# A float32 attention block on one core: other tables of side work in the TensorE stream

## The diff under test

The tables `plain`, `values`, `norm`, `tokens`, `next` and `proj` are replaced by others with the same totals of every kind; `rows` and `end` stay. With them come other slots for the statistics, their means and the normalisation of tokens, for the denominators and their reciprocals, for the cast of the output, and another set of slots in which ScalarE empties the banks ahead of its exponentials (`LATE`). No function changes. Each pair is (ahead of the value products, behind them).

```diff
@@ -25,111 +25,111 @@
 
 WORK = {
     "plain": (
-        ((("qn", 0, 5),), (("qn", 0, 1), ("mt", 1, 1))),
-        ((), (("row", 0, 1),)),
-        ((), (("qn", 0, 1), ("row", 0, 1), ("qn", 1, 1))),
-        ((), (("row", 0, 1),)),
-        ((), (("row", 0, 2), ("qn", 1, 2))),
+        ((("qn", 0, 5),), ()),
+        ((), (("mt", 1, 1), ("qn", 0, 2), ("row", 0, 1))),
+        ((), ()),
+        ((), (("qn", 0, 1), ("qn", 1, 1), ("row", 0, 1))),
+        ((), (("row", 0, 2),)),
+        ((), ()),
+        ((("row", 0, 1), ("qn", 1, 1)), (("row", 0, 1),)),
         ((("row", 0, 1),), (("qn", 0, 4), ("row", 0, 2))),
-        ((), (("row", 0, 1),)),
-        ((), (("row", 0, 2), ("qn", 1, 1))),
-        ((), (("mt", 0, 1),)),
-        ((("qn", 0, 1),), (("row", 0, 1),)),
-        ((), (("row", 0, 1),)),
-        ((), ()),
-        ((("row", 0, 1),), (("row", 0, 1),)),
-        ((), (("qn", 1, 8), ("row", 0, 1))),
-        ((), ()),
+        ((), ()),
+        ((("mt", 0, 1), ("row", 0, 1)), ()),
+        ((), ()),
+        ((("row", 0, 2),), ()),
+        ((), (("row", 0, 2),)),
+        ((), (("qn", 1, 10),)),
+        ((("row", 0, 2),), ()),
         ((), ()),
     ),
     "values": (
-        ((("v", 0, 17),), (("row", 0, 2), ("v", 1, 7))),
-        ((), (("v", 1, 1), ("mt", 1, 1))),
-        ((), (("v", 1, 8), ("row", 0, 2), ("v", 0, 6))),
-        ((("v", 0, 1), ("row", 0, 1)), (("v", 1, 2),)),
-        ((("v", 1, 2),), (("v", 1, 3),)),
-        ((("v", 1, 1), ("row", 0, 2)), (("qn", 0, 6),)),
-        ((), (("row", 0, 2), ("qn", 1, 3))),
-        ((), (("mt", 0, 1), ("qn", 0, 2))),
-        ((), (("qn", 1, 2), ("row", 0, 2))),
-        ((), ()),
-        ((("row", 0, 2),), ()),
-        ((("qn", 0, 4),), (("row", 0, 1),)),
+        ((("v", 0, 13),), ()),
+        ((), (("row", 0, 1), ("mt", 1, 1), ("v", 0, 10))),
+        ((("row", 0, 2),), (("v", 1, 2),)),
+        ((), (("row", 0, 1),)),
+        ((), (("v", 0, 1), ("row", 0, 2))),
+        ((("v", 1, 22), ("row", 0, 1)), (("qn", 0, 2),)),
+        ((("row", 0, 1),), (("row", 0, 1),)),
+        ((), (("qn", 1, 1), ("qn", 0, 4))),
+        ((), ()),
+        ((("row", 0, 2), ("qn", 1, 2)), (("mt", 0, 1), ("qn", 0, 5), ("qn", 1, 1))),
         ((), (("row", 0, 2),)),
-        ((), (("qn", 1, 7),)),
-        ((), ()),
+        ((), ()),
+        ((), (("row", 0, 2), ("qn", 0, 1))),
+        ((), (("qn", 1, 8),)),
+        ((), (("row", 0, 1),)),
         ((), ()),
     ),
     "norm": (
-        ((("qn", 0, 6),), (("row", 0, 2),)),
-        ((), (("qn", 0, 1), ("mt", 1, 1))),
-        ((("row", 0, 2),), (("qn", 0, 1),)),
-        ((), (("row", 0, 2),)),
-        ((), (("row", 0, 1),)),
-        ((("row", 0, 1),), ()),
-        ((), (("qn", 0, 2), ("mean", 0, 1))),
-        ((("row", 0, 1),), (("var", 0, 1),)),
-        ((("row", 0, 2),), (("qn", 0, 1), ("mt", 0, 1))),
-        ((), (("qn", 1, 1), ("qn", 0, 1))),
-        ((), (("row", 0, 2), ("qn", 1, 1))),
-        ((), (("row", 0, 2),)),
-        ((), (("qn", 1, 6),)),
-        ((), (("row", 0, 1),)),
-        ((("qn", 1, 3),), (("qn", 1, 1),)),
+        ((("qn", 0, 6),), ()),
+        ((("row", 0, 2),), ()),
+        ((("mt", 1, 1),), (("row", 0, 2),)),
+        ((), (("row", 0, 1),)),
+        ((("row", 0, 1),), (("qn", 0, 1),)),
+        ((), (("row", 0, 1),)),
+        ((), (("row", 0, 2), ("mean", 0, 1), ("qn", 0, 3))),
+        ((("row", 0, 1),), (("row", 0, 1), ("var", 0, 1))),
+        ((), (("mt", 0, 1),)),
+        ((), (("qn", 0, 1),)),
+        ((), (("row", 0, 1),)),
+        ((("qn", 1, 2),), (("qn", 0, 1), ("row", 0, 2))),
+        ((), (("qn", 1, 1),)),
+        ((("qn", 1, 1),), (("row", 0, 1), ("qn", 1, 2))),
+        ((("row", 0, 1),), (("qn", 1, 6),)),
         ((), ()),
     ),
     "tokens": (
-        ((("row", 0, 1),), (("row", 0, 1),)),
-        ((), (("xt", 0, 4), ("row", 0, 1))),
+        ((("xt", 0, 4),), (("xt", 1, 4), ("row", 0, 1))),
+        ((("mt", 1, 1),), ()),
+        ((), (("xt", 2, 4), ("row", 0, 2), ("xt", 3, 4))),
+        ((), ()),
+        ((), ()),
+        ((("row", 0, 1),), ()),
+        ((("row", 0, 1),), ()),
+        ((), (("mean", 1, 1), ("row", 0, 2))),
         ((), (("row", 0, 2),)),
-        ((("xt", 1, 4), ("mt", 1, 1)), (("row", 0, 2), ("xt", 2, 4))),
-        ((), ()),
-        ((), (("row", 0, 2), ("xt", 3, 4))),
-        ((), ()),
-        ((), (("row", 0, 1),)),
-        ((("row", 0, 1),), ()),
-        ((), (("mt", 0, 1), ("mean", 1, 1))),
-        ((("row", 0, 1),), (("var", 1, 1),)),
+        ((), (("var", 1, 1), ("row", 0, 2))),
+        ((), (("row", 0, 1), ("mt", 0, 1))),
+        ((("row", 0, 2),), ()),
+        ((), ()),
+        ((("xt", 4, 4),), ()),
         ((), (("row", 0, 2),)),
-        ((), ()),
-        ((("row", 0, 2),), ()),
-        ((), (("xt", 4, 4),)),
         ((), ()),
     ),
     "next": (
         ((("xt", 5, 4),), ()),
-        ((("mt", 1, 1),), (("xt", 6, 4),)),
+        ((), (("xt", 6, 4),)),
+        ((("mt", 1, 1),), (("qk", 0, 12),)),
         ((), (("xt", 7, 4),)),
-        ((), (("qk", 0, 12),)),
-        ((("v", 0, 22),), ()),
-        ((), (("v", 0, 2), ("row", 0, 2))),
-        ((), (("row", 0, 1), ("qk", 1, 12), ("v", 1, 14))),
-        ((), (("v", 1, 10), ("row", 0, 1))),
-        ((("v", 2, 4), ("row", 0, 2)), (("v", 2, 5), ("v", 3, 10))),
-        ((("row", 0, 2), ("v", 2, 2)), (("row", 0, 1), ("v", 2, 13), ("v", 3, 11))),
-        ((("row", 0, 1), ("v", 3, 3)), (("qn", 0, 1), ("row", 0, 2))),
-        ((), (("mt", 0, 1), ("qn", 0, 4))),
-        ((("qn", 0, 2),), (("qn", 0, 5), ("row", 0, 2), ("qn", 1, 3))),
-        ((), (("qn", 1, 9), ("row", 0, 1))),
-        ((), (("row", 0, 1),)),
+        ((), ()),
+        ((), (("v", 0, 24), ("row", 0, 1), ("qk", 1, 3))),
+        ((("qk", 1, 5),), (("qk", 1, 4), ("row", 0, 1))),
+        ((("v", 1, 24),), (("row", 0, 2), ("v", 2, 9))),
+        ((("v", 2, 1), ("row", 0, 2)), (("v", 2, 10), ("v", 3, 6))),
+        ((), (("v", 2, 4), ("v", 3, 7), ("row", 0, 2))),
+        ((("v", 3, 11),), (("mt", 0, 1),)),
+        ((("row", 0, 2), ("qn", 0, 7)), (("qn", 0, 1), ("qn", 1, 2), ("row", 0, 2))),
+        ((), (("qn", 0, 1), ("row", 0, 2))),
+        ((), (("qn", 0, 3), ("qn", 1, 10))),
+        ((), (("row", 0, 2),)),
         ((), ()),
     ),
     "proj": (
-        ((), (("row", 0, 1),)),
+        ((), ()),
+        ((("mt", 1, 1),), (("row", 0, 2),)),
         ((), (("row", 0, 2),)),
-        ((), (("mt", 1, 1),)),
-        ((("row", 0, 1),), (("row", 0, 1),)),
-        ((("row", 0, 1),), (("proj", 0, 12), ("row", 0, 2))),
+        ((), (("row", 0, 2), ("proj", 0, 12))),
         ((), (("row", 0, 2), ("proj", 1, 12))),
-        ((), (("proj", 2, 12), ("row", 0, 1))),
-        ((), (("row", 0, 1),)),
-        ((("proj", 3, 12),), ()),
-        ((("row", 0, 1),), (("proj", 4, 12),)),
-        ((), (("proj", 5, 12),)),
-        ((), (("proj", 6, 12), ("mt", 0, 1))),
-        ((), (("proj", 7, 12),)),
-        ((), (("qn", 0, 12), ("qn", 1, 12), ("row", 0, 2))),
-        ((), (("row", 0, 1),)),
+        ((), (("row", 0, 1),)),
+        ((("mt", 0, 1),), (("proj", 2, 12),)),
+        ((), (("proj", 3, 12), ("row", 0, 2))),
+        ((), ()),
+        ((("proj", 4, 12),), (("row", 0, 1),)),
+        ((), (("row", 0, 1), ("proj", 5, 12))),
+        ((("row", 0, 1),), (("proj", 6, 12),)),
+        ((("row", 0, 1),), (("proj", 7, 12),)),
+        ((), (("qn", 0, 12), ("qn", 1, 10))),
+        ((("row", 0, 1), ("qn", 1, 2)), ()),
         ((), ()),
     ),
     "rows": (
@@ -172,15 +172,15 @@
 
 TAKE_QN = 13
 
-STAT_SLOTS = ((0, 3, 3, 4), (7, 7, 8, 8))
-
-MEAN_SLOTS = (5, 8)
-
-NORM_SLOTS = ((12, 12, 14, 14), (12, 12, 13, 15))
-
-DEN_SLOTS = (7, 0)
-
-INV_SLOTS = (9, 1)
+STAT_SLOTS = ((1, 4, 4, 5), (3, 3, 5, 7))
+
+MEAN_SLOTS = (6, 7)
+
+NORM_SLOTS = ((13, 15, 15, 15), (11, 12, 14, 15))
+
+DEN_SLOTS = (9, 1)
+
+INV_SLOTS = (10, 2)
 
 ROWS_SLOTS = (12, 4)
 
@@ -188,14 +188,14 @@
 
 END_DEN, END_INV, END_ROWS, END_OUT = (8, 0), (10, 3), (10, 4), (12, 5)
 END_BIAS = (9, 11)
-EARLY_ROWS, EARLY_OUT = (12, 4), (13, 5)
+EARLY_ROWS, EARLY_OUT = (12, 3), (13, 4)
 
 
 PROJ_SLOTS = tuple(slot for slot, sides in enumerate(WORK["proj"]) for kind, a, n in sides[0] + sides[1] if kind == "proj" and n == 12)
-CAST_SLOTS = (0, 2, 3, 4, 5, 6, 8, 9)
+CAST_SLOTS = (0, 1, 2, 3, 4, 6, 7, 9)
 SPLIT_SLOTS = tuple(slot + 1 for slot in CAST_SLOTS)
 
-LATE = {"plain": (2, 3, 5, 8, 9, 10, 12, 14), "tokens": (2, 4, 5, 6, 7, 8, 9, 11, 12, 13), "next": (0, 1, 2, 4, 6, 7, 8, 10, 11, 13, 14), "proj": (1, 4, 5, 6, 8, 9, 10, 14), "values": (1, 2, 4, 6, 7, 8, 10, 11, 12, 14), "norm": (1, 2, 5, 6, 7, 8, 9, 10, 11, 14)}
+LATE = {"plain": (0, 1, 2, 3, 4, 6, 7, 8, 9, 13, 14), "tokens": (1, 2, 3, 7, 8, 11, 14), "next": (0, 1, 3, 6, 7, 8, 9, 10, 11, 12, 14, 15), "proj": (4, 5, 7, 8, 12, 14), "values": (2, 3, 5, 6, 8, 9, 10, 13, 14), "norm": (0, 1, 4, 7, 8, 9, 10, 12, 15)}
 
 
 def step_kind(h, has_next, proj):
```

(23 more changed lines are left out.)

## The program it belongs to

```python
def ref(x, Wq, Wk, Wv, Wproj, bproj):          # x: (16, 512, 32, 32), group-normalised, then read as (B, 1024, 512)
    q = einsum('btc,hcd->bhtd', xs, Wq)        # 8 heads of 64; k and v likewise
    scores = einsum('bhtd,bhsd->bhts', q, k) * scale
    att = softmax(scores, axis=-1)
    out = einsum('bhts,bhsd->bhtd', att, v)
    out = out.transpose(0, 2, 1, 3).reshape(B, T, -1) @ Wproj + bproj
    return reshape(out, (B, C, H, W))
# x = x + ref(_gn(x), ...)   with _gn: 32 groups, mean and variance over each
```

## The kernel as it stood

| what | value |
|---|---|
| time, median of 3 runs | 4464.39 us (4460.46 to 4466.83) |
| profiled execution: its own time / span of its trace | 4464.95 us / 4463.1 us |
| TensorE (PE) busy | 4421.6 us, 99% of the span |
| ScalarE (ACT) busy | 2995.6 us, 67% |
| GpSimd (POOL) busy | 2862.6 us, 64% |
| VectorE (DVE) busy | 2615.5 us, 59% |
| packets of the main DMA queue, share of the 16 DMA engines | 16.3% |

### Its profile

The page is one execution under the profiler, slowest core; times in us unless marked ns, Lnnn a source line. Parts: engine busy times, 40 slices in busy tenths (PEclk is TensorE's granted clock), DMA queues, the critical chain, the costliest instruction groups (busy, mean ns, idle before and its releaser), DMA issues.

```text
span 4463.1 us, 61817 instructions
## 1 busy us (share of the span) xinstructions
PE 4421.6 (99%) x20864; PEld 3610.2 (81%) x20864; DVE 2615.5 (59%) x5063; ACT 2995.6 (67%) x5644; POOL 2862.6 (64%) x2227
## 2 busy tenths in 40 slices
PE   8999999999999999999999999999999999999999
PEld 7888888887888888888888888878888888888886
DVE  6665656656565565656656566465664656646554
ACT  5766757667576675766757567575775757757576
POOL 5666656666666566665666656666666666566566
PEclk9999999999999999999999999999999999999999
DMA  2111111111112111111121111211111111121101
GB/s 77 38 53 48 37 59 36 55 46 38 59 34 60 42 37 59 39 59 41 34 60 40 60 39 32 60 40 62 38 33 59 48 59 33 36 65 39 59 25 56
DMA packets 156826, 211.42 MB, mean 47 GB/s; under 512 B 56545, under 2 KB 57569, under 8 KB 156513
## 3 DMA queue, kind: packets, MB, share of 16 engines
q1 hardware_dynamic: 156512, 207.47, 16.3%
HBM read 105.12 MB, written 34.08 MB: 31 GB/s over the span
## 4 chain that ended last, share of the span: by engine, by line
PE 92%; DVE 3%; ACT 2%; POOL 1%; issue 1%; DMA 1%; SPq 0%; DVEq 0%; POOLq 0%; ACTq 0%
PE bank L663 15%; PE bank L715 10%; PE bank L881 10%; PE bank L708 10%; PE bank L709 10%; PE bank L883 10%; PE bank L882 10%; PE bank L675 8%; PE bank L693 8%; DVE xs L1073 1%; PE bank L681 1%; POOL prob_l L1294 1%; DVE smax L1106 1%; ACT prob_h L899 1%; PE bank L700 1%
## 5 line engine op out<-in xcount | busy, mean ns | idle before, releaser
L1294 POOL TENSOR_TENSOR prob_l<-prob,prob_h 128x512 fp32r<-128x512 f32 x1660 | 2142.2, 1294 | 1415.4 <-ACT prob_h L899 1381.5
L1106 DVE TENSOR_REDUCE smax<-bank 128x1 f32<-128x512 f32 x2048 | 1346.5, 684 | 843.9 <-PE bank L715 832.8
L899 ACT ACTIVATE prob<-bank 128x512 f32<-128x512 f32 x2048 | 1231.2, 601 | 675.2 <-PE bank L709 577.4
L899 ACT ACTIVATE prob_h<-bank 128x512 fp32r<-128x512 f32 x2048 | 1230.6, 601 | 394.0 <-PE bank L883 304.5
L708 PE MATMUL bank<-q_hh,k_hl 128*128 128x512 f32 x2048 | 830.0, 405 | 0.0
L881 PE MATMUL bank<-prob_h,vh 128*128 128x512 f32 x2048 | 816.0, 398 | 6.9 <-ACT acc L1018 4.4
L709 PE MATMUL bank<-q_lm,k_h 65*128 65x512 f32 x2048 | 811.6, 396 | 0.0
L882 PE MATMUL bank<-prob_h,vl 128*128 128x512 f32 x2048 | 806.5, 394 | 0.0
L883 PE MATMUL bank<-prob_l,vh 128*128 128x512 f32 x2048 | 806.0, 394 | 0.0
L715 PE MATMUL bank<-k_hl,q_hh 128*128 128x512 f32 x2048 | 709.0, 396 | 4.7 <-DVE smax L1106 4.5
L1043 DVE TENSOR_TENSOR prob_l<-prob,prob_h 128x512 fp32r<-128x512 f32 x388 | 315.6, 813 | 300.1 <-ACT prob_h L899 299.9
(11 more groups left out here) (83 smaller groups left out, 5052.6 us busy)
## 6 DMA issues: line engine op xcount, KB each, us to landing
xs<-in_x SPq DMA_DIRECT2D x252, 256.0 KB, 2.9
q_hh<-q_hh SPq DMA_DIRECT2D x256, 128.0 KB, 2.2
k_hl<-k_h SPq DMA_DIRECT2D x256, 128.0 KB, 2.3
inv_b<-inv_dram SPq DMA_DIRECT2D x256, 128.0 KB, 2.8
out_x<-xs SPq DMA_DIRECT2D x128, 256.0 KB, 2.0
q_lm<-q_lm SPq DMA_DIRECT2D x256, 2.0 KB
den<-acc SPq DMA_DIRECT2D x256, 2.0 KB, 1.7
inv_dram<-inv SPq DMA_DIRECT2D x256, 2.0 KB, 1.4
```

Of the source, the lines that this page charges most:

```text
L899: return nc.scalar.activation(out, ps[ST + bank][:, :], ACT.Exp, scale=SCALE)
L1106: nc.vector.tensor_reduce(smax[:, 2 * t + half:2 * t + half + 1], ps[SM + turn][:, :], AX.X, ALU.max).then_inc(rows_used, 1)
L1294: nc.gpsimd.tensor_tensor(prob_l[:, r3, :], prob[:, ring2, :], prob_h[:, r3, :].bitcast(F32), ALU.subtract).then_inc(prob_l_pool, 1)
```

## Expected

TensorE was taken to bound the kernel, with unchanged matmuls, so only waits could change. The sum was 4464 - 8 (accumulator wait) - 3 (hidden waits) + 3 (empty slots) = 4456 us, between 4436 and 4475 us.

## Measured

Change in run time: -0.24%.

The changed kernel takes 4455.78 us (median of 12 runs, 4445.89 to 4456.21) against 4465.26 us before (12 runs, 4460.46 to 4466.83): 9.5 us less, ratio 0.9976, 95% interval 0.9969 to 0.9984.

A forecast was written before the change was run, and what follows sets the result against it.

The forecast's parts named there:

- the three terms of the sum: Accumulator wait 8 us won, a few us of hidden waits won (3 in the sum), about 3 us given back for empty slots.
- TensorE bounds, the matmuls are the same, only waits can change: Whole kernel: number and size of matmuls stay, so the busy floor stays; some 50 us could be won at most.
- Hidden waits in long matmuls, 23 us on the first score matmul: First score matmul averages 405 ns against 394 without a wait, 23 us over 2048; first value matmul 398 ns, 8 us.
- few us of the hidden terms: Share of the waits inside score and value matmul durations taken as won, 3 us in the sum.
- The wait for the accumulator copy, 8 us of 24.4: Copy of the accumulator bank, 24.4 us in 67 cases: a third, 8 us, taken as won.
- A slot without side work is about 2.0 us of TensorE: Such a slot has about 2.0 us of matmuls, while ScalarE needs 1.2 us for two exponentials, more when emptying a bank.
- The 3 us given back for them: Loss of about 3 us for the new plain table's five empty slots where there were three.
- Row scores in slot 14 of plain and values heads win: Slot 14, empty before while a q/k bank is emptied, carries rows after; no size of its own given.
- The way to the other side, packed row scores that VectorE cannot follow: Packed rows and bare slots add 0.15 us per head, 128 heads, about 19 us: 4475 us; slower given 0.21.

## Afterwards

### Why the prediction was right in its sum and wrong in half of its terms

The forecast was 4456 us (4436 to 4475) and the time 4455.78 us. That they agree so closely is luck: two of the three terms of the sum stand for effects that did not exist, and they cancel. The main cause of the 9.5 us: single waits of TensorE in a few slots of the tokens, next and proj heads (45 of 128) went, and smaller ones came. The largest is settled by a run: with nothing changed but GpSimd's normalisation moved from slot 13 to 14 of the proj heads the old kernel took 4459.33 us, 6.0 us less, since VectorE's difference there no longer ran into GpSimd's pass (0.69 us instead of 1.49) and emptied the last projection bank in time. The changed tables also end that collision, since GpSimd's pass is over before VectorE's begins, and the slot's wait falls from 0.39 us to none. A collision of the same kind stood behind the wait of slot 14 of the tokens heads (0.34 us, 5.3 us in all): VectorE normalised the token that TensorE transposes there in 1.50 us or more instead of 0.55 us in 14 of 15 batches, and only those 14 waited.

- **TensorE bounds, the matmuls are the same, only waits can change: right.** The waits, slot by slot, fell by 13.3 us, the span by 12.7 us.
- **Hidden waits in long matmuls, 23 us on the first score matmul: wrong, there was no wait.** In the trace before, 296 of the 2048 follow a transpose or a small statistics matmul directly and show 478 to 480 ns on average, by what stands ahead; the others average 393 ns. 296 x 87 ns = 26 us is the whole excess. It is no time lost: such a matmul starts 0.03 us behind its transpose and the next one 0.32 us behind it, together 0.35 us, where the steady steps of a transpose and a matmul make 0.34 us. The new tables put such small instructions ahead of it only 106 times and ahead of other matmuls more often, so its mean fell to 397 ns while those of the row scores and the first value matmul rose to 402 and 401 ns. Nothing was won there, and the "few us of the hidden terms" had no source.
- **The wait for the accumulator copy, 8 us of 24.4: right mechanism, size and place off.** It fell to 19.6 us, by 4.8 us, and only 4.4 us of the 24.4 were idle time ahead of the matmuls themselves; the rest was ahead of their weight loads, which overlap them. The forecast looked behind slot 7 of plain, values and proj heads; there slot 8 waited 0.03 us at most, before and after. The gain is in slot 0 of the tokens heads, where four token transposes now stand between the scores and the value products: 0.38 to 0.04 us, 5.0 us over 15. With them moved behind the value products the wait was back at 0.48 us in each batch, though the median rose by 3.0 us only, which is not clear of noise.
- **A slot without side work is about 2.0 us of TensorE: wrong, it is 1.16 us.** The step was to add up durations of 394 to 405 ns; matmuls start every 0.23 us and overlap. The Trainium skill says in Perfetto Trace Analysis (Tensor Engine Instruction (MATMUL, LD_WEIGHTS)) that the end of a TensorE instruction is estimated, not observed. The trace agrees: it shows 0.39 us where the next matmul starts after 0.23 us. ScalarE's 1.2 us of exponentials are then longer than such a slot, not well below it. Even so, the five empty slots of the new plain table show 0.00 to 0.01 us of waiting: they stand apart, and scores run three slots ahead. The 3 us given back for them were not due.
- **Row scores in slot 14 of plain and values heads win: wrong.** With the plain, values and norm tables alone changed, the kernel took 4473.63 us, 8.7 us more than before: TensorE waits at the start of the following tokens head for the maxima of just those rows, 11.0 us in all. Only with the new tokens table, which begins with transposes, is slot 14 free of charge. The tokens, next and proj tables alone gave 6.0 us, both together 9.5 us.
- **The way to the other side, packed row scores that VectorE cannot follow: real, but elsewhere.** Not 0.15 us in each of 128 heads, but 0.65 us in slot 11 of the tokens heads (0.09 before), 8.3 us in all. It can't simply be taken off: with these two row scores behind the value products the kernel took 4470.14 us, 14.4 us more than the change, since each batch then met GpSimd and VectorE in each other's way and waited 1.1 us for a normalised token instead. Its price was also added up wrong: 19 us on top of 4464 us is 4483 us, above the stated range, and 4475 us is 19 us on top of the forecast of 4456 us.
- **ScalarE's order was not priced at all.** Back at the old sets under the new tables the kernel took 4635.03 us. The sets in which it empties a bank ahead of its exponentials are part of the tables.

So the sum -8 - 3 + 3 us met a result made of -6.3 (proj), -4.2 (next), -2.8 (tokens), -2.7 (plain) and +3.3 us (values and norm), which none of its terms but the copy's named. What stays open: why the medians show only 3.0 us of the 6.5 us that the trace shows for the copy; and how much the end owes to slot 1 of the next heads (8.0 us gone, 4.2 us new in slot 2) and slot 14 of the tokens heads (5.3 us gone, 4.1 us new in slot 13), which were read from traces and not changed alone.

### What to carry to other kernels

Where one engine is 99% busy, read its waits from the starts of its instructions, slot by slot, and not from mean durations or idle sums: a longer mean may only tell what stands in front. An order of work is one thing with its neighbours: the end of one table, the start of the next and the order on the engine that empties the banks are worth a number only together, and a wait that looks like waste can be what keeps two other engines apart. Before work is put on a second engine in a slot, look what its neighbour does to the instruction that frees the bottleneck's bank.

### What the runs showed of the hardware

VectorE's passes over two SBUF tiles stretch when they begin while GpSimd is in a pass of its own. In the trace before, L1043, VectorE's difference, takes 0.67 to 0.70 us in 311 of 388 cases, and 1.40 us on average in the 57 that begin with more than 0.05 us of GpSimd's normalisation L1321 to go (0.85 us on average); after the change there are 29 such cases, at 1.00 us with 0.44 us to go. The busy time of L1043 fell by 33.8 us with it (315.6 to 281.8 us). Of that, 12.8 us fell in slot 13 of the proj heads, where ending the collision alone brought the end 6.0 us nearer; what the other 21.0 us were worth was not tried. The Trainium skill's SBUF — State Buffer (Who interferes with whom) has it as an exclusive lock on a shared pair of ports: a VectorE instruction with two SBUF inputs contends with a GpSimd instruction that reads SBUF, and the order of issue decides which one blocks. The trace agrees: the stretched one ends 0.55 to 0.57 us after GpSimd's, however much of that was to go (0.11 to 1.25 us). GpSimd's small pass L1271 (128x4) did not do it: 15 times L1043 began with 0.66 us or more of it to go and took 0.69 us.

VectorE's normalisation L1073, with one SBUF tile as input, does the same: 0.53 to 0.55 us alone, and where it begins inside GpSimd's L1294 or L1321 it ends 0.28 to 0.29 us after that one (57 cases before, 66 after). In one case the trace has it begin 0.03 us ahead of GpSimd's pass (1356.27 and 1356.30) and it is still the one that is stretched. So near a tie the recorded starts do not tell who wins. A tie decided anew in each batch makes steps: in the trace of the changed kernel, batches without the collision take 275.2 to 275.9 us, and the four with it 277.0 to 278.3 us. That may be much of the spread of its runs (4445.89 to 4456.21 us), which was not tested.
